# Routing steps of four batches in other units of an attention kernel, maxima turned in bf16, the output bias as three bf16 rows

**Trace summary.** How to read it: one execution, slowest core, us unless ns; L and a number is a source line. 1 busy time by engine, 2 the same in 40 slices (tenths; PEclk the granted TensorE clock), 3 DMA queues, 4 the chain that set the end, 5 groups by cost and what they waited for, 6 DMA issues and landing times.

```text
span 531.9 us, 19074 instructions
## 1 busy us (share of the span) xinstructions
PE 407.3 (77%) x7130; PEld 320.9 (60%) x7131; DVE 353.8 (67%) x784; ACT 294.5 (55%) x692; POOL 258.7 (49%) x365
## 2 busy tenths in 40 slices
PE   0647767799979797979797959689789989999400
PEld 0313433577767585757575748577678878989400
DVE  4896677478777776768696655567566666666335
ACT  1224547567867474747464757336567767776300
POOL 2699950023343737373646575777244344444410
PEclk9967889699998989998899989899899999999955
DMA  9433322000000101010002201214322122220069
GB/s 265 152 99 100 117 85 105 2 4 4 4 4 9 39 14 33 14 34 19 28 20 69 63 26 53 62 62 133 87 63 57 48 60 60 60 63 32 30 193 290
DMA packets 38684, 35.40 MB, mean 67 GB/s; under 512 B 4208, under 2 KB 33776, under 8 KB 38480
## 3 DMA queue, kind: packets, MB, share of 16 engines
q1 hardware_dynamic: 31184, 19.08, 13.0%
q0 software_dynamic: 5696, 13.64, 7.7%
q10 hardware_dynamic: 1728, 1.60, 1.0%
HBM read 21.55 MB, written 12.75 MB: 64 GB/s over the span
## 4 chain that ended last, share of the span: by engine, by line
PE 31%; POOL 16%; issue 16%; DVE 14%; DMA 14%; ACT 4%; SPq 3%; ACTq 1%; DVEq 1%; POOLq 0%
DMA ys<-qc,early 9%; POOL slots L511 7%; PE M L664 5%; PE M L667 3%; POOL ys L521 3%; PE R L787 3%; PE R L634 2%; DVE rden L1122 2%; PE M L575 2%; PE R L773 2%; DMA kc<-ys 2%; DVE early L1069 2%; PE M L578 2%; PE R L642 2%; PE R L774 2%
## 5 line engine op out<-in xcount | busy, mean ns | idle before, releaser
L521 POOL DMA_INDIRECT ys<-qc,early x78 | 77.6, 994 | 83.9 <-DMA ys<-qc,early 45.4
L1115 DVE TENSOR_REDUCE negx<-R 128x8 f32<-128x1024 f32 x64 | 78.0, 1219 | 29.5 <-PE R L642 29.2
L1307 DVE TENSOR_TENSOR pr<-vz,pr 128x512 f16<-128x512 f32 x78 | 54.2, 694 | 50.0 <-ACT pr L974 49.9
L974 ACT ACTIVATE pr<-vz 128x512 f16<-128x512 f32 x78 | 49.1, 629 | 52.1 <-DVE vz L1302 50.9
L511 POOL DMA_INDIRECT slots<-rows,posi x64 | 64.5, 1007 | 23.7 <-issue 18.5
L954 ACT ACTIVATE pr<-R 128x1024 f32<-128x1024 f32 x64 | 65.9, 1029 | 13.0 <-PE R L652 11.7
L1302 DVE SCALAR_TENSOR_TENSOR vz<-R,qc 128x512 f32<-128x512 f32 x78 | 53.6, 687 | 20.7 <-ACT qc L969 11.5
L787 PE MATMUL R<-wdx,pr 128*128 x936 | 61.3, 224 | 4.0 <-DVE pr L1307 3.9
L787 PEld LDWEIGHTS R<-wdx,pr 128*128 128x128 f16 x936 | 57.2, 101 | 6.2 <-issue 5.0
L664 PE MATMUL M<-pr,vz 128*32 128x128 f32 x1024 | 56.1, 293 | 3.5 <-DVE oT L1128 1.9
L667 PE MATMUL M<-pr,oz 128*32 128x128 f32 x1024 | 54.3, 285 | 0.0
(11 more groups left out here) (197 smaller groups left out, 1026.1 us busy)
## 6 DMA issues: line engine op xcount, KB each, us to landing
early<-slots SPq DMA_DIRECT2D x39, 132.0 KB, 2.3
kc<-ys SPq DMA_DIRECT2D x16, 256.0 KB, 4.6
x<-in_x SPq DMA_DIRECT2D x4, 512.0 KB, 8.6
ctxT<-in_ctxT SPq DMA_DIRECT2D x8, 256.0 KB, 3.4
rows<-in_wgT POOLq DMA_DIRECT2D x4, 512.0 KB, 4.5
rows<-in_wuT POOLq DMA_DIRECT2D x4, 512.0 KB, 4.2
wdx<-in_wdT SPq DMA_DIRECT2D x1, 2048.0 KB, 8.3
out<-x SPq DMA_DIRECT2D x8, 256.0 KB, 4.5
```

Source lines behind the costliest of these rows:

```text
L521: pool.indirect_dma_start(out=ys[:, :], out_offset=bass.IndirectOffsetOnAxis(ap=xt[:, ring, h, P:P + 1].bitcast(I32), axis=0), in_=yw[:, p ...
L1115: dve.tensor_reduce(negx[:, half, 64 * half:64 * half + 64].rearrange("p (i w) -> p i w", i=2)[:, :, 0:HG], R[:, 2 * (u % 3):2 * (u % 3) + ...
L1307: dve.tensor_tensor(hidl[:, 2 * par + hf], hid[:, 2 * par + hf], hidh[:, 2 * par + hf], ALU.subtract).then_inc(s_hl, 1)
```

**Timings so far.**

| | us |
|---|---|
| median of 3 | 535.46 |
| lowest to highest | 534.21 to 536.48 |
| the profiled execution, and its span | 533.74, 531.9 |
| busy in the span: PE, DVE | 407.3 (77%), 353.8 (67%) |
| busy in the span: ACT, POOL | 294.5 (55%), 258.7 (49%) |

**Computes.**

```python
h = layernorm(x)                                      # x, ctx: (32, 128, 128)
q, k, v = h @ w_q.T + b_q, ctx @ w_k.T + b_k, ctx @ w_v.T + b_v    # 16 heads of 8
s = where(causal, q k^T / sqrt(8), -inf)
x = x + (softmax(s) @ v) @ w_o.T + b_o
f = layernorm(x)                                      # 4096 tokens of 128
top_v, top_i = top_k(f @ gate_w.T, 2); p = softmax(top_v)
x = x + sum over the two experts e of p_e * ((silu(f @ wg[e].T) * (f @ wu[e].T)) @ wd[e].T)
```

**Change tried.** Ten of the functions that place a routing step in a unit give other units: in attention, tokens and rows come one unit later, turn, logits, choose and count two, rank three (from 8q + 22 to 8q + 25), place two, and the four scatters of a q go from 8q + 25 to 28 to 8q + 27, 28, 30 and 31. The last q keep some units of their own. Each of the four places of a row buffer gets its own semaphore, so that a row waits for the scatter of its own place and not for all four. ScalarE writes the normalised rows after the exp of its unit in place of before it, with one instruction for both copies. GpSimd does the inverse root, count, tokens and scatters of a unit before its residual, and in the units from SLOT on stores the results of three tiles in place of eight; `yw` has eight places in place of four. The negated maxima are bf16, and so is the matmul that turns them. The output bias is added by a bf16 matmul of ones with three rows (its bf16 value, that of the remainder, and that of the rest) in place of an f32 matmul of the identity with a full tile.

```diff
@@ -40,9 +40,10 @@
...
 K2 = NT - K1
-YR = 4
+YR = XR
 SLOT = NU + 1
 LAST = SLOT + 18
+EARLY = 3
@@ -92,47 +93,56 @@
 def u_tokens(q):
-    return 8 * q + 16 if q < NQ - 1 else SLOT + 6
+    return 8 * q + 17 if q < NQ - 1 else SLOT + 8
 def u_rows(b):
-    return 2 * b + 14 - b % 4 if b < NB - 4 else SLOT + 5 + b % 4 // 2
+    return 2 * b + 15 - b % 4 if b < NB - 4 else SLOT + 5 + b % 4 // 2 * 2
 def u_turn(b):
-    return 2 * b + 15 - b % 4 if b < NB - 4 else SLOT + 7
+    return 2 * b + 17 - b % 4 if b < NB - 4 else SLOT + 8
 def u_logits(b):
-    return 2 * b + 16 - b % 4 if b < NB - 4 else SLOT + 9
+    return 2 * b + 18 - b % 4 if b < NB - 4 else SLOT + 9
 def u_choose(q, half):
-    return 8 * q + 18 + 2 * half if q < NQ - 1 else SLOT + 10
+    return 8 * q + 20 + 2 * half if q < NQ - 1 else SLOT + 10
 def u_count(q):
-    return 8 * q + 21 if q < NQ - 1 else SLOT + 11
+    return 8 * q + 23 if q < NQ - 1 else SLOT + 11
 def u_rank(q):
-    return 8 * q + 22 if q < NQ - 1 else SLOT + 13
+    return 8 * q + 25 - q // (NQ - 2) if q < NQ - 1 else SLOT + 13
 def u_place(q):
-    return 8 * q + 24 if q < NQ - 1 else SLOT + 14
+    return 8 * q + 26 - q // (NQ - 2) if q < NQ - 1 else SLOT + 14
 def u_scatter(q, i):
-    return (8 * q + 25 if q < NQ - 1 else SLOT + 15) + i
+    if q == NQ - 2:
+        return SLOT + (9, 10, 12, 13)[i]
+    if q == NQ - 3:
+        return SLOT + (2, 3, 5, 5)[i]
+    return 8 * q + (27, 28, 30, 31)[i] if q < NQ - 1 else SLOT + 15 + i
+
+
+def u_result(j):
+
+    return SLOT + (7, 8, 14)[j]
 def due(u, when, count):
@@ -182,6 +192,9 @@
...
         ident4 = sb("ident4", [P, P], BF16)
+        identb = sb("identb", [P, P], BF16)
+        bobs = sb("bobs", [P, 2, P], BF16)
+        bobr = sb("bobr", [P, P], BF16)
         sel = sb("sel", [P, HG, P], BF16)
...
@@ -194,7 +207,7 @@
...
         early = sb("early", [P, XR * 2 * RW])
-        negx = sb("negx", [P, 2, P])
+        negx = sb("negx", [P, 2, P], BF16)
         negT = sb("negT", [P, 2, P], BF16)
...
@@ -210,7 +223,7 @@
...
         t2 = sb("t2", [P, 4])
-        mv2 = sb("mv2", [P, 4, 2])
+        mv2 = sb("mv2", [P, 2, 4, 2])
         st2 = sb("st2", [P, 4, 6])
...
@@ -245,7 +258,7 @@
...
         xtl = after_q[:, 5120:5120 + 2 * TW].rearrange("p (n t) -> p n t", n=2)
-        yw = after_q[:, 6144:6144 + 2 * YR * TW].bitcast(F32).rearrange("p (n h d) -> p n h d", n=YR, h=2)
+        yw = kc[:].rearrange("p g t -> p (g t)")[:, 0:2 * YR * TW].bitcast(F32).rearrange("p (n h d) -> p n h d", n=YR, h=2)
         sg = after_q[:, 8192:8192 + 2048].bitcast(F32).rearrange("p (n c) -> p n c", n=2)
...
@@ -272,7 +285,7 @@
...
         done = tb1[:, 368:377]
-        yin = kc[:].rearrange("p g t -> p (g t)")[:, 0:16 * GT].bitcast(F32).rearrange(
+        yin = after_q[:, 0:16 * GT].bitcast(F32).rearrange(
             "p (n k b d) -> p n k b d", n=4, k=2, b=GB)
...
@@ -300,6 +313,7 @@
...
             "lo_ready", "v_ready", "stacked_psum", "stacked_act", "stacked_dve")]
+        s_bias = sem("out_bias_rows")
         s_spare_pool, s_spare_dve = sem("spare_pool"), sem("spare_dve")
...
@@ -309,7 +323,7 @@
...
             "rank_psum", "rank_copied", "position_chain", "positions_ready", "pad_tile_ready", "tok_ready")]
-        s_scat = [sem("scattered_0"), sem("scattered_1")]
+        s_scat = [[sem(f"scattered_{r}_{i}") for i in range(4)] for r in range(2)]
         (s_t1, s_tab1, s_tot, s_tab, s_padw, s_dump) = [sem(n) for n in (
...
@@ -356,8 +370,9 @@
...
             sp.wait_ge(s_tab1, 1)
-            sp.wait_ge(s_scat[0], 128 * ((QT + 1) // 2))
-            sp.wait_ge(s_scat[1], 128 * (QT // 2))
+            for i in range(4):
+                sp.wait_ge(s_scat[0][i], 32 * ((QT + 1) // 2))
+                sp.wait_ge(s_scat[1][i], 32 * (QT // 2))
             for j in range(K1):
...
@@ -366,7 +381,8 @@
...
             for r in range(2):
-                sp.wait_ge(s_scat[r], 128 * NQ // 2)
+                for i in range(4):
+                    sp.wait_ge(s_scat[r][i], 32 * NQ // 2)
             for j in range(K1, 2 * XR):
...
@@ -410,6 +426,7 @@
...
             pool.memset(pre[:], 0.0)
+            pool.memset(bobr[:], 0.0).then_inc(s_bias, 1)
             pool.memset(ebig[:], math.e)
...
@@ -442,6 +459,21 @@
...
             pool.memset(rows[:].rearrange("p r j k c -> p (r j k) c")[:, :, P + 2:RW], 0.0)
+            pool.wait_ge(s_set, 3)
+            pool.tensor_copy(bobs[:, 0, :], bob[:]).then_inc(s_bias, 1)
+            pool.wait_ge(s_bias, 2)
+            pool.tensor_tensor(bob[:], bob[:], bobs[:, 0, :], ALU.subtract).then_inc(s_bias, 1)
+            pool.wait_ge(s_bias, 3)
+            pool.tensor_copy(bobs[:, 1, :], bob[:]).then_inc(s_bias, 1)
+            pool.wait_ge(s_bias, 4)
+            pool.tensor_tensor(bob[:], bob[:], bobs[:, 1, :], ALU.subtract).then_inc(s_bias, 1)
+            pool.wait_ge(s_bias, 5)
+            pool.tensor_copy(bobr[0:1, :], bobs[0:1, 0, :]).then_inc(s_bias, 1)
+            pool.wait_ge(s_bias, 6)
+            pool.tensor_copy(bobr[32:33, :], bobs[32:33, 1, :]).then_inc(s_bias, 1)
+            pool.wait_ge(s_bias, 7)
+            pool.tensor_copy(bobr[64:65, :], bob[64:65, :]).then_inc(s_bias, 1)
+
             NW = 7
             def down_low(e):
@@ -470,14 +502,15 @@
...
                 pool.wait_ge(s_nw, c + 5)
-                pool.tensor_tensor(t2[:], y2[:], mv2[:, :, 0], ALU.mult).then_inc(s_nw, 1)
+                pool.tensor_tensor(t2[:], y2[:], mv2[:, q % 2, :, 0], ALU.mult).then_inc(s_nw, 1)
                 pool.wait_ge(s_nw, c + 6)
...
             def tokens(q):
                 ring = q % 2
-                after(pool, s_scat[ring], 128 * (q // 2))
+                for i in range(4):
+                    after(pool, s_scat[ring][i], 32 * (q // 2))
                 for k in range(2):
...
@@ -510,7 +543,7 @@
...
                         out=slots[:, :], out_offset=bass.IndirectOffsetOnAxis(ap=posi[:, ring, k, i:i + 1], axis=0),
-                        in_=rows[:, ring, i, k, :], in_offset=None).then_inc(s_scat[ring], 16)
+                        in_=rows[:, ring, i, k, :], in_offset=None).then_inc(s_scat[ring][i], 16)
             def add(j, ring, par, earlier):
@@ -526,26 +559,25 @@
...
                     down_low(u // 3 - 1)
-                for b in due(u, u_add, NB):
-                    residual(b)
                 for q in due(u, u_root, NQ):
                     inverse_root(q)
-                for q in due(u, u_tokens, NQ):
-                    tokens(q)
                 for q in due(u, u_count, NQ):
...
                         powers(q)
+                for q in due(u, u_tokens, NQ):
+                    tokens(q)
                 for q in range(NQ):
...
                             scatter(q, i)
-                if u >= SLOT + 4 and (u - SLOT) % 2 == 0:
-                    j = (u - SLOT - 4) // 2
+                for b in due(u, u_add, NB):
+                    residual(b)
+                for j in due(u, u_result, EARLY):
                     add(j, j % XR, j % YR, 0)
-            for j in range((LAST - SLOT - 4) // 2 + 1, 2 * XR):
+            for j in range(EARLY, 2 * XR):
                 add(j, j % XR, j % YR, 32 * ((j - 1) // XR + 1) if j > K1 else 0)
...
@@ -671,7 +703,7 @@
             def project_out(b):
                 pe.wait_ge(s_no, b + 1)
-                pe.matmul(M1[:, PROJ:PROJ + P], identf[:], bob[:], start=True, stop=False)
+                pe.matmul(M1[:, PROJ:PROJ + P], onesb[:], bobr[:], start=True, stop=False)
                 pe.matmul(M1[:, PROJ:PROJ + P], oT[:, b % 2, :], wo[:], start=False, stop=True).then_inc(s_pj, 1)
             def turn_rows(b):
@@ -719,6 +751,7 @@
...
             pe.wait_ge(s_setq, 5)
+            pe.wait_ge(s_bias, 8)
             for i in range(2):
...
@@ -732,7 +765,7 @@
...
                     pe.wait_ge(s_nm, u + 1)
-                    pe.transpose(M1[:, MAXT:MAXT + P], negx[:, u % 2, :], identf[:]).then_inc(s_mT, 1)
+                    pe.matmul(M1[:, MAXT:MAXT + P], negx[:, u % 2, :], identb[:], start=True, stop=True).then_inc(s_mT, 1)
                 if u + 1 < NU:
...
@@ -901,11 +934,9 @@
...
                 act.wait_ge(s_inv, q + 1)
-                after(act, s_scat[q % 2], 128 * (q // 2))
-                for k in range(2):
-                    ins = act.activation(rows[:, q % 2, i, k, 0:P], x[:, b, :], ACT.Identity,
-                                         scale=y2[:, i:i + 1], bias=nmr[:, i:i + 1])
-                ins.then_inc(s_rows, 1)
+                after(act, s_scat[q % 2][i], 32 * (q // 2))
+                act.activation(rows[:, q % 2, i, :, 0:P], x[:, b, :].unsqueeze(1).to_broadcast([P, 2, P]), ACT.Identity,
+                               scale=y2[:, i:i + 1], bias=nmr[:, i:i + 1]).then_inc(s_rows, 1)
             def aside(u):
@@ -933,6 +964,9 @@
...
                     act.activation(rk[:], M1[:, RANK:RANK + 5 * E], ACT.Identity).then_inc(s_rkc, 1)
+
+            def rows_of(u):
+
```

(14 more changed lines are left out.)

**Effect.** Run time went down by 3.8%.

The changed kernel takes 515.78 us (median of 4, 513.93 to 516.19) against 535.97 us for the kernel before (median of 4); the ratio is 0.9619, with a 95% interval of 0.9582 to 0.9656. It is 20 us faster.

What follows compares the result with a forecast made beforehand. The prediction took TensorE to bound the kernel through most of attention, stalled by GpSimd. It summed 25 (stalls) + 5 (bf16) + 5 (first tiles) - 6 (first tile) = 29 us off 535.5: 507 us, range 495 to 525.

Steps and rivals of the forecast that it cites:

- The stalls: In attention TensorE's six waits for rank's input from GpSimd go: about 30 us won, of which VectorE may take back 5.
- bf16: In attention, the turn of the maxima and the bias matmul in bf16 might give about 10 us, of which half lasts.
- The turn: Turn of the maxima on TensorE's path in each attention unit, 0.16 to 0.21 us; bf16 might give 64 x 0.1 us.
- The bias matmul: On TensorE's path each second unit, about 0.2 us of its pair's 0.42; bf16 might give 32 x 0.13 us.
- The first tiles: Two TensorE stalls, 10.6 us, shrink, winning 5 us; later scatters cost some 6 us of waiting and slow clock at first turn.
- The result stores: In the first tiles, fewer result stores ahead of the last count help shrink TensorE's two stalls, 5 us taken in all.
- the deeper ring of results: The ring holding tile results gets deeper; priced at nothing.
- The rival: Stalls only move, to GpSimd's scatters and first tile; VectorE sets the pace, about 538 us; within 0.5% 0.03, slower 0.03.

**Why the prediction was right, and where its sum was off.**

The main cause of the 20 us: in attention TensorE no longer waits for GpSimd's count ahead of rank (19.7 us in six waits before), nor runs at a low granted clock behind these waits (mean 0.93 over eight units before, 1.00 now); and this works only because a row now waits for the scatter of its own place. With the moves and the waits per place but f32 matmuls the kernel took 520.4 us against 534.5. With everything changed but the wait for one place it took 538.2 us, so all the gain was gone. In the kernel before, with rank alone moved two units later and place and scatters one, it took 553.0 us, and ScalarE waited 41.0 us for scatters; with the same moves and waits per place, 521.6 us. The link is the row buffer: a later rank pushes the scatters of four batches toward the first row that is written into the same buffer two groups on.

The predicted sum was 30 us for attention and bf16, 6 lost at the first tile, 5 won in the first tiles: 29 in all, 507 us. In the traces it holds to 2 us up to the eleventh feed-forward tile (tile 10): the changed kernel is 31.9 us ahead at unit 62, 26.3 at tile 0 and 30.8 at tile 10. Then it loses 9.9 us up to tile 13.

- **The stalls, 30 us less 5 for VectorE.** Right in size. With the matmuls still in f32 the 36 units from 20 to 56, with five of the six stalls, took 94.7 us in place of 117.8: 23.1 us, 4.6 a stall, where the prediction had 5.0 before and 4.2 after VectorE's share. That the changed kernel then runs into VectorE is shown by eight units in which it is busy for 93% and by TensorE's waits for the normed output, 9.2 us in place of 1.9. But the mechanism was half of it: the prediction gave the whole gain to the units of count and rank and priced the waits per place nowhere. Without them it would have forecast the same, and that kernel took 538.2 us. It was right because the change happened to contain what its argument left out.
- **bf16, about 10 us of which half lasts.** Right: with the two matmuls back in f32 the kernel took 520.4 us, 4.6 more than with bf16, and from unit 20 to 56 it took 4.8 us more. The turn was priced well: at full granted clock (110 to 150 us) its mean time is 293 ns in f32 and 219 ns in bf16. The bias matmul was priced too low: 0.2 us were taken as its half of a pair of 0.42 us, but the 0.42 us are the bias matmul alone, which is two instructions in f32 (64 in the trace before, 32 after). The Trainium skill, "FP8 and Floating Point Precision", section "TensorE Precision Notes", has f32 take four passes through the array; the trace agrees in that the f32 turn is the longer one, but its modelled ends don't show a ratio of four.
- **The first tiles: 5 us won from rank's waits, 6 lost at the first tile.** Right. TensorE's waits for rank's input there fell from 10.6 to 6.4 us, and tiles 0 to 10 took 4.5 us less. From unit 62 to tile 0 it took 14.8 us in place of 9.2, of which 5.3 are a wait for the tile's input, since the scatters that it needs leave GpSimd in unit 63 in place of 60. With these scatters in units 59 to 61 the wait was 3.0 us and that stretch 3 us shorter.
- **The result stores.** This is the step that failed, and most of the reason why the kernel takes 516 us and not 507. The prediction counted the fewer early stores of results only as a gain for GpSimd, and the deeper ring of results, which lets them be put off, "at nothing". Only three results are stored ahead of the last scatters, where the kernel before stored one every second unit. The buffer of tile 3 is freed late, SyncE's read of tile 11 waits for it, its padding stores wait behind that read, and tile 13 waits for the padding: TensorE stands for 10.2 us in two waits there, against 2.5 before, and tiles 10 to 13 take 9.9 us longer. With the results of tiles 3 and 4 stored between the last scatters the kernel took 508.7 us; in its trace the edit wins 5.9 us behind tile 10.
- **The rival (538 us, the stalls only move, to GpSimd's scatters and the first tile).** It didn't come true, but waits can move there: with the wait for all four places put back ScalarE waited 17.8 us for scatters in attention, and the kernel took 538.2 us. That the time is the rival's is chance, since it had VectorE set the pace and no wait for a buffer.

What remains open: how the 12 us in attention that a later rank and waits per place do not give divide between count's unit, GpSimd's order, rows behind exp and the later turn. In whole time these moves and the fewer early stores together bring nothing beyond the spread (521.6 us without them, 520.4 with them, both with f32 matmuls), since what is won in attention is lost up to tile 13; which part of that loss is the stores' was not tried with f32. Behind tile 38 the profiled run of the changed kernel took 40.4 us to its end and that of the kernel before 37.5, but other runs with the changed rings 38.3 to 38.8, so that I give this difference no cause.

**What to carry to other kernels.**

Where a step is moved later in a software pipeline to give its producer slack, follow its outputs to the buffer's next writer: count the units between the last read of a buffer and the first write of its next use, and let each writer wait for its own place only. When an engine's queue is thinned by putting work (here the stores of results) behind other work, ask which buffer that work frees and which in-order queue stands behind the reader of that buffer; a wait at its head delays everything behind it, needed or not.

**What the runs showed of the hardware.**

After a stall of 3.4 us TensorE's groups of eight matmuls took 0.43 us and later 0.22, and a stretch of eight units with one such stall had a mean granted clock of 0.93, of 1.00 without one and of 0.83 with the longer waits of the run with rank moved alone. One stall of 3.05 us of wait cost 5.2 us in all: the four units around it took 15.2 us, and 10.1 us without the stall and with the same f32 matmuls. From the start of GpSimd's instruction to the landing the indirect stores of results took 2.2 us (median) in the first tiles and up to 3.4, of which the instruction itself has 0.96, so the profiled instruction is the smaller part of what a waiting reader sees.
